# Second-layer attention of a two-layer transformer: heads in pairs on 64-row halves, two fp32r parts instead of three bf16 ones, masks as rows of the product

## The edit

Queries and keys are split into two fp32r parts; the four part-by-part products take 32 rows. The page mask becomes 24 further rows of queries and keys (eight tiles, three pages each), filled once per buffer, so that scores and maximum products come out masked; GpSimd's masking and the mask products are gone. With two rows for the maximum, a head needs 58 rows: the even heads of a pair lie on rows 0 to 63, the odd ones on rows 64 to 127. Maximum products go to two regions, a wide one of two banks (14 uses per unit) and a narrow one of one bank (12 uses), each used again when its last reduction is over. Value products are issued in blocks of two chunks, after every fourth slot. The multiplication by the reciprocal sums is one instruction per half, and the heads' buffer has another order of its axes.

```diff
-PARTS = 3
+PARTS = 2
...
-        part = [k.sb(f"p1_part{i}", [P, PARTS, SEQ], BF16) for i in range(2)]
+        part = [k.sb(f"p1_part{i}", [P, PARTS, SEQ], F32R) for i in range(2)]
...
-                        act.wait_ge(rest_done, b * 2 + i + 1)
-                        nc.scalar.copy(part[i][:, 1, :], rest[:]).then_inc(mid_done, 1)
...
-                        nc.vector.tensor_tensor(rest[:], t_cos[:], part[i][:, 0, :], ALU.subtract)\
-                            .then_inc(rest_done, 1)
-                        dve.wait_ge(mid_done, n + 1)
-                        nc.vector.tensor_tensor(part[i][:, 2, :], rest[:], part[i][:, 1, :], ALU.subtract)\
+                        nc.vector.tensor_tensor(part[i][:, 1, :], t_cos[:], part[i][:, 0, :].bitcast(F32), ALU.subtract)\
...
+    PAIRS_H = QUAD // 2
+    PRODUCTS = PARTS * PARTS * DH1
+    MASKS = TILES * (P // PAGE - 1)
+    ROWS = PRODUCTS + MASKS
     ROWS_M = ROWS + PARTS
+    BASE = P // 2
     SLOTS = 2 * NCH
-    RING = 6
-    PV_LAG = 2
+    RING = 8
+    ROUNDS = NCH // 2
+    BUFS = 3
+    WIDE, NARROW = 0, 1
...
+    wide_jobs = [("head pair", hp, t, c) for t, c in ((3, 0), (4, 0), (5, 0), (6, 0), (7, 0), (7, 1))
+                 for hp in range(PAIRS_H)] + [("all heads", None, t, c) for t, c in ((1, 0), (5, 1))]
+    narrow_jobs = [job for t, c in ((0, 0), (4, 1))
+                   for job in [("parity", h2, t, c) for h2 in range(2)]
+                   + [("head", (h2, hp), t + 2, c) for h2 in range(2) for hp in range(PAIRS_H)]]
+    W, N = iter(wide_jobs), iter(narrow_jobs)
+    early_jobs = [next(W if k == "w" else N) for k in "nwwnwwnn"]
+    rest_jobs = [next(W if k == "w" else N) for k in "wnwnwnwnwwnwnwnwnw"]
...
-        misc = k.ps("a1_misc", [P, BANKS, HALF])
+        wide_ps = k.ps("a1_wide", [P, 2, HALF])
+        narrow_ps = k.ps("a1_narrow", [P, HALF])
...
-        ST_DMAS = 2 * PARTS * PARTS + 1
-        DIAG = [i for i, (half, j, _, _) in enumerate(CHUNKS) if j // (TILES // 2) == half]
+        ST_DMAS = 4 * PARTS * PARTS + 1
+        M_DMAS = 2 * PARTS
...
+                rows = [of(src[which * PARTS + part].rearrange("(g hp h2 d) t -> g h2 d hp t", g=QUADS, hp=PAIRS_H, h2=2),
+                           quad) for part in range(PARTS)]
                 for a in range(PARTS):
-                    row0 = a * (PARTS * DH1)
                     for b in range(PARTS):
                         part = a if which == 0 else b
-                        rows = src[which * PARTS + part].rearrange("(g h d) t -> g d h t", g=QUADS, h=QUAD)
-                        sp.dma_start(st[b3][row0 + b * DH1:row0 + (b + 1) * DH1, :, :], of(rows, quad))\
-                            .then_inc(st_loaded[b3], 16)
+                        for h2 in range(2):
+                            row0 = BASE * h2 + (a * PARTS + b) * DH1
+                            sp.dma_start(st[b3][row0:row0 + DH1, :, :].bitcast(F32), rows[part][h2])\
+                                .then_inc(st_loaded[b3], 16)
...
-            for i in DIAG:
-                for hp in range(2):
-                    slot = 2 * i + hp
-                    kit.ge_apart(pool, exp_done, u * SLOTS + slot + 1)
-                    blk = prob[slot % RING][:, :, 0:P].rearrange("p h (g q) -> p h g q", q=PAGE)
-                    nc.gpsimd.affine_select(out=blk, in_=blk, compare_op=ALU.is_ge, fill=0.0, base=PAGE - 1,
-                                            pattern=[[0, 2], [PAGE, P // PAGE], [0, PAGE]], channel_multiplier=-1)\
-                        .then_inc(masked, 1)
+                    for h2 in range(2):
+                        row = BASE * h2 + ROWS + a
+                        sp.dma_start(q_st[bn][row:row + 1, :, :].bitcast(F32).rearrange("o hp (t c) -> o (hp t) c", c=P),
+                                     neg_part[h2 * (PAIRS_H * TILES):(h2 + 1) * (PAIRS_H * TILES), a, :].bitcast(F32))\
+                            .then_inc(m_stacked, 16)
...
-                    ge(act, pv_chunks, u * NCH + (s // 2 - RING // 2 + 1))
+                    if s % 4 == 0:
+                        ge(act, pv_pairs, u * ROUNDS + (s // 4 - RING // 4 + 1))
...
+            if s == 0:
+                pe.wait_ge(m_stacked, u * (16 * M_DMAS) + 16 * M_DMAS)
+            ge(pe, exp_done, u * SLOTS + s - 1)
+            for h2 in range(2):
+                mm = nc.tensor.matmul(score_ps[:, s % 2, h2, 0:width],
+                                      rows_of_head(k_st[b3], h2, ROWS_M)[:, hp, j * P:(j + 1) * P],
+                                      rows_of_head(q_st[b3], h2, ROWS_M)[:, hp, q0:q0 + width], start=True, stop=True)
+            mm.then_inc(scored, 1)
+        def pe_pv(pe, m, b3, pair):
+            pe.wait_ge(exp_done, m * SLOTS + 4 * pair + 4)
+            for i in (2 * pair, 2 * pair + 1):
+                half, j, width, _ = CHUNKS[i]
+                if j == 0:
+                    ge(pe, out_evac[1 - half], m + half)
+                last_j = max(c[1] for c in CHUNKS if c[0] == half)
+                for h in range(QUAD):
+                    slot = (2 * i + h // 2) % RING
+                    mm = nc.tensor.matmul(out_ps[h * V_COLS:(h + 1) * V_COLS, HALF - width:HALF],
+                                          v_st[b3][:, j, h, :], prob[slot][:, h % 2, 0:width],
+                                          start=j == 0, stop=j == last_j)
+            mm.then_inc(pv_pairs, 1)
...
+            back = back_to_same_region(u, at)
+            if back is not None:
+                ge(pe, free, number - (back - 1))
             if kind == "max":
-                ahead, h, t, c, key0, keys = arg
+                ahead, shape, which, t, c = arg
                 bn = (b3 + ahead) % BUFS
-                diagonal = key0 + keys == (t + 1) * P
-                mm = nc.tensor.matmul(misc[:, bank, 0:keys], q_st[bn][0:ROWS, h, t * P:(t + 1) * P],
-                                      k_st[bn][0:ROWS, h, key0:key0 + keys], start=True, stop=not diagonal)
-                if diagonal:
-                    mm = nc.tensor.matmul(misc[:, bank, keys - P:keys], identb[:], page_mask[:],
-                                          start=False, stop=True)
+                keys = keys_of(t, c)
+                def piece(to, h2, hp):
+                    return nc.tensor.matmul(to, rows_of_head(q_st[bn], h2, ROWS)[:, hp, t * P:(t + 1) * P],
+                                            rows_of_head(k_st[bn], h2, ROWS)[:, hp, c * HALF:c * HALF + keys],
+                                            start=True, stop=True)
+                if shape == "head pair":
+                    for h2 in range(2):
+                        mm = piece(wide_ps[:, h2, 0:keys], h2, which)
+                elif shape == "all heads":
+                    for hp in range(PAIRS_H):
+                        for h2 in range(2):
+                            mm = piece(wide_ps[:, h2, hp * keys:(hp + 1) * keys], h2, hp)
+                elif shape == "parity":
+                    for hp in range(PAIRS_H):
+                        mm = piece(narrow_ps[:, hp * keys:(hp + 1) * keys], which, hp)
+                else:
+                    mm = piece(narrow_ps[:, 0:keys], *which)
...
+                if s % 4 == 3:
+                    pair = s // 4 - 1
+                    m, c, bm = (u, pair, b3) if pair >= 0 else (u - 1, ROUNDS - 1, (b3 - 1) % BUFS)
...
+                    to, frm = m[:, c, :, which, t], wide_ps[:, :, 0:keys]
+                elif shape == "all heads":
+                    to, frm = m[:, c, :, :, t], wide_ps[:].rearrange("p a (b k) -> p a b k", b=PAIRS_H)
+                elif shape == "parity":
+                    to, frm = m[:, c, which, :, t], narrow_ps[:, 0:PAIRS_H * keys].rearrange("p (b k) -> p b k", b=PAIRS_H)
+                else:
+                    to, frm = m[:, c, which[0], which[1], t:t + 1], narrow_ps[:, 0:keys]
+                nc.vector.tensor_reduce(to, frm, AX_X, ALU.max).then_inc(free, 1)
...
-                nc.vector.tensor_tensor(neg_rest[:], neg[:], neg_part[:, 0, :], ALU.subtract).then_inc(rest_done, 1)
-                dve.wait_ge(rest_done, n + 1)
-                nc.vector.tensor_copy(neg_part[:, 1, :], neg_rest[:]).then_inc(mid_done, 1)
-                dve.wait_ge(mid_done, n + 1)
-                nc.vector.tensor_tensor(neg_part[:, 2, :], neg_rest[:], neg_part[:, 1, :], ALU.subtract)\
+                nc.vector.tensor_tensor(neg_part[:, 1, :], neg[:], neg_part[:, 0, :].bitcast(F32), ALU.subtract)\
...
-                for t in range(TILES // 2):
-                    rows = to[:, bass.ds(((m >> 2) & (BATCH - 1)) * SEQ + (arg * (TILES // 2) + t) * P + col0, QUAD * DH1)]
-                    ins = nc.vector.tensor_tensor(rows.rearrange("p (h d) -> p h d", d=DH1), turned[:, t, :, 0:DH1],
-                                                  rs[:, t, :].unsqueeze(2).to_broadcast([P, QUAD, DH1]), ALU.mult)
-                ins.then_inc(free, 1)
+                to = out[:].rearrange("p q t c -> p (q t c)")
```

(133 more changed lines are left out.)

121 lines of the change are left out of this document (47 added, 74 removed).

## What the kernel has to compute

```python
def _L1_attn_ref(x, wq, w_down, wk_up, wv_up, wo):      # B, T, E = 4, 1024, 128
    H, D = 16, 8
    q = (x @ wq).reshape(B, T, H, D)
    lat = x @ w_down
    k = (lat @ wk_up).reshape(B, T, H, D)
    v = (lat @ wv_up).reshape(B, T, H, D)
    q, k = _apply_rope(q, cos, sin), _apply_rope(k, cos, sin)
    scores = jnp.einsum('bqhd,bkhd->bhqk', q, k) * scale
    pages = jnp.arange(T) // 32
    allowed = pages[None, :] <= pages[:, None]
    scores = jnp.where(allowed[None, None], scores, jnp.finfo(scores.dtype).min)
    attn = jax.nn.softmax(scores, axis=-1)
    out = jnp.einsum('bhqk,bkhd->bqhd', attn, v).reshape(B, T, E)
    return out @ wo
```

## The kernel as it stood

| | |
|---|---|
| median of three runs | 2324.38 us (2316.33 to 2332.89) |
| the profiled execution's own time | 2334.71 us, span 2332.9 us |
| mean granted TensorE clock in it | 0.878 |
| busy: TensorE, VectorE, ScalarE, GpSimd | 1824.9, 1414.3, 1201.5, 497.7 us |
| DMA | 239.46 MB, mean 103 GB/s |

### Profiler output for the unedited kernel

How to read it: one execution, slowest core, us unless ns; L and a number is a source line. 1 busy time by engine, 2 the same in 40 slices (tenths; PEclk the granted TensorE clock), 3 DMA queues, 4 the chain that set the end, 5 groups by cost and what they waited for, 6 DMA issues and landing times. The chain is left out here.

```text
span 2332.9 us, 39770 instructions
## 1 busy us (share of the span) xinstructions
PE 1824.9 (78%) x11300; PEld 1121.2 (48%) x11300; DVE 1414.3 (61%) x2718; ACT 1201.5 (52%) x1688; POOL 497.7 (21%) x804
## 2 busy tenths in 40 slices
PE   1599999999999999525718369999999984508993
PEld 1466666666666666325713223333333334306993
DVE  4276776676776676623454467877887835403665
ACT  1487878787878787203412205555565561202441
POOL 0012111112111121134400101221222221371442
PEclk9999999999999999757956559989999996658997
DMA  4566665566665565501144432323322307110224
GB/s 165 145 146 159 158 160 144 142 146 158 158 159 143 142 148 124 125 24 54 56 169 138 150 83 38 60 36 54 59 50 43 58 3 152 35 51 22 61 61 127
DMA packets 158933, 239.46 MB, mean 103 GB/s; under 512 B 21691, under 2 KB 107932, under 8 KB 158205
## 3 DMA queue, kind: packets, MB, share of 16 engines
q1 hardware_dynamic: 148102, 222.90, 39.5%
q0 software_dynamic: 6592, 13.56, 1.7%
q10 hardware_dynamic: 4160, 2.10, 0.3%
HBM read 87.18 MB, written 50.17 MB: 59 GB/s over the span
## 5 line engine op out<-in xcount | busy, mean ns | idle before, releaser
L1012 ACT ACTIVATE a_p<-a_score 128x1024 f32<-128x1024 f32 (+3 forms) x384 | 300.9, 810 | 266.0 <-PE a_score L1029 262.4
L1118 DVE TENSOR_REDUCE a_mx<-a_misc 128x1 f32<-128x512 f32 (+3 forms) x768 | 377.1, 549 | 93.4 <-PE a_misc L1060 66.4
L438 ACT ACTIVATE a_p<-a_score 128x1024 f32<-128x1024 f32 (+3 forms) x384 | 290.7, 809 | 182.5 <-PE a_score L464 179.3
L1057 PE MATMUL a_misc<-a_k,a_q 72*128 72x512 bf16 (+3 forms) x768 | 254.9, 353 | 86.2 <-DMA a_v<-values 66.2
L464 PE MATMUL a_score<-a_q,a_kh 128*128 128x512 f32 (+3 forms) x768 | 275.1, 369 | 22.8 <-DMA a_q<-a_stage 19.3
L480 PE MATMUL a_out<-a_p,a_v 128*64 128x512 f32 (+3 forms) x1536 | 289.6, 498 | 0.0
L395 POOL TENSOR_SCALAR_AFFINE_SELECT a_p<-a_p 128x256 f32<-128x256 f32 x256 | 124.4, 517 | 719.2 <-ACT a_p L451 719.2
L451 ACT ACTIVATE a_p<-a_p 128x2560 f32<-128x2560 f32 (+1 forms) x128 | 274.6, 2145 | 1.1
L464 PE MATMUL a_score<-a_q,a_kl 128*128 128x512 f32 (+3 forms) x768 | 255.1, 349 | 0.0
L1029 PE MATMUL a_score<-a_q,a_k 128*128 128x512 bf16 (+3 forms) x768 | 238.0, 337 | 1.5 <-ACT a_p L1012 1.3
L610 DVE TENSOR_TENSOR a_part<-a_part,a_p 128x1024 f32<-128x1024 f32 (+3 forms) x256 | 224.0, 875 | 8.5 <-ACT a_p L451 1.8
(11 more groups left out here) (205 smaller groups left out, 2796.8 us busy)
## 6 DMA issues: line engine op xcount, KB each, us to landing
a_kh<-a_stage SPq DMA_DIRECT2D x128, 256.0 KB
a_kl<-a_stage SPq DMA_DIRECT2D x128, 256.0 KB
a_q<-a_stage SPq DMA_DIRECT2D x128, 256.0 KB
a_xt<-xt SPq DMA_DIRECT2D x32, 512.0 KB
a_q<-qk_parts SPq DMA_DIRECT2D x144, 64.0 KB
a_k<-qk_parts SPq DMA_DIRECT2D x144, 64.0 KB
values<-p_v SPq DMA_DIRECT2D x16, 512.0 KB, 5.3
a_v<-values SPq DMA_DIRECT2D x16, 512.0 KB
```

Source lines behind the costliest of these rows:

```text
L438: nc.scalar.activation(chunk_of(prob[p], c), score_ps[:, c % 2, :, 0:width], ACT.Tanh, scale=scale / clamp).then_inc(tanh_done, 1)
L1012: nc.scalar.activation(prob[s % RING][:, :, 0:width], score_ps[:, s % 2, :, 0:width], ACT.Exp, scale=scale).then_inc(exp_done, 1)
L1057: mm = nc.tensor.matmul(misc[:, bank, 0:keys], q_st[bn][0:ROWS, h, t * P:(t + 1) * P], k_st[bn][0:ROWS, h, key0:key0 + keys], start=True, ...
L1118: nc.vector.tensor_reduce(m[c][:, h, t:t + 1], misc[:, bank, 0:keys], AX_X, ALU.max).then_inc(free, 1)
```

## Measured

Change in run time: +3.8%.

| | median of 10 runs | range |
|---|---|---|
| before | 2320.43 us | 2313.85 to 2332.89 |
| changed | 2407.93 us | 2389.98 to 2421.98 |

The ratio is 1.0375, 95% interval 1.0343 to 1.0407: the change makes the kernel slower by about 87 us. The forecast was 2248 us.

A forecast was written before the change was run, and what follows sets the result against it. VectorE was to bound the group, though not alone: 24.3 us of work plus 5 to 6 us of stalls, about 30 us. Gains of 80, 6 and 5 us less 13 gave about 78 us: 2248 us, range 2200 to 2300.

The forecast's parts named there:

- the 78 us of gain: Whole kernel: 80 us over fourteen steady groups, 6 from first and last phases, 5 from the projection, less 13 at the start.
- VectorE's work per unit: Second-layer attention: reductions fall from 48 to 26, with fewer multiplies and a shorter split, so 28.7 becomes 24.3 us per group.
- Products of two heads on separate row halves: Second-layer attention, TensorE: expected to overlap, halving scores and most maximum products, some 7 us per group.
- The projection's shorter chain: Projection: its shorter chain was to give 5 us.
- The start: Start: was to cost 13 us, since mask rows queue behind two groups' loads.
- the stalls of a unit: Steady group: partly exposed wide-region refills and two-chunk blocks of nearly 2 us add 5 to 6 us to 24.3, about 30 us.
- The unit to start from: Second-layer attention before the change: sixteen head groups at about 35.7 us each, of which 5.7 us were to be saved.
- its shorter TensorE work: Second-layer attention: mask products gone, about 1.7 us per group; overlapped row halves, some 7 us per group.
- the fp32r type costs little: TensorE products: first-layer fp32r ones cost 369 ns, bf16 ones 337, so the type was to cost little.
- The clock: Second-layer attention: granted clock 0.95 to 0.98 before; its fall as TensorE's work thins was named only in the case against.
- The last unit and the first phase: First and last phases of the attention: together they were to give 6 us.
- The strongest case against: Halves don't overlap or clock falls, and every reduction waits with two regions: group 37 us, kernel 2350 us; slower by over 1%: 0.08.

## Afterwards

### Why the prediction was wrong

**The cause.** The kernel is slower because value products go out in blocks of two chunks. With that part alone put back to single chunks, the changed kernel takes 2331.19 us instead of 2407.93 and stands at 1.0024 (0.9998 to 1.0049) of the kernel before. With that part alone added to the kernel before, it takes 2403.52 us instead of 2327.01, a ratio of 1.0319 (1.0280 to 1.0359). TensorE works in order. A block of two 512-column chunks takes 1.7 to 1.9 us at 2.4 GHz, and in that time no score and no maximum product is made. Scores have two buffers and the maximum two regions, so ScalarE and VectorE run dry: 2.09 us and 1.58 us idle behind one block. Afterwards TensorE waits for them in its turn: 49.8 us for reductions of the wide region between 1400 and 1880 us. That explains the loss. It does not explain why the 78 us of gain that were forecast are missing even without the blocks; the steps below do in part.

**What was right, and the small terms.** VectorE's work per unit (a batch and four heads, sixteen in all) was forecast at 24.3 us, and the windows show 24.1 to 24.4 us in every steady unit but the first and the last. (The gain in it was overrated, 4.4 us against 2.5, since the same windows show 26.6 to 26.7 us in most units of the kernel before and not the 28.7 that the prediction added up from mean lengths.) Products of two heads on separate row halves do overlap: two 512-column products take 0.50 us in the timeline, where one alone took 0.38 us in the kernel before. The Trainium skill describes both sides of this. "TensorE: Matmul & The Clock Gate", section "Part 3: Packing small matmuls — row/col tiling", says that tiles in separate row groups run at the same time, and these records agree. "TensorEngine Tiling (Array Packing)", section "PSUM Bottleneck", says that "Tiling speeds up TensorE but not PSUM evacuation", and the trace agrees too: the reductions stay at 24 us a unit however fast the products are. The projection's shorter chain was forecast at 5 us; from the layer normalization to the attention stage it took 132.4 us instead of 146.8, a gain of 14.4, of which 10.3 are left at the stage's start since the stages ahead had run 4.2 us later in that execution. The start was forecast to cost 13 us and cost 15.7 (9.6 in the kernel with single chunks, which has the same transfers); the first product waits for the constant rows, which are issued behind two units' loads.

**The step that failed: the stalls of a unit.** The prediction added 5 to 6 us of stalls to 24.3 us of VectorE work and reached 30 us. The steady unit took 36.30 us, so the stalls are 12 us. The prediction had named both mechanisms, the refill of the wide region and the block that outlasts the queue, but counted the block as a part of a small sum. Its own numbers already spoke against that: one wide and one narrow reduction are 1.6 to 1.8 us of queued work, the block nearly 2 us, and there are six blocks in a unit. What it left out is that the block finds the queue half empty, since TensorE fills a region only when it gets to it in order (behind the block shown above VectorE had one reduction of 0.56 us), and that ScalarE starves as well. With single chunks the stalls fall to 9 us a unit (33.15 us), and in the one unit with the clock at 0.98 to 6.6 us (30.71 us for 24.14 us of work). The forecast of 30 us is near that unit, and near no unit of the kernel that was measured. The stalls also hold a wait that the prediction had no term for: TensorE waits for the transfers of a later unit, 18.2 us in the kernel before, 17.0 in the changed one and 21.9 with single chunks between 1400 and 1880 us. It is no cause of the loss.

**The unit to start from.** The prediction took 35.7 us for a unit of the kernel before. That spreads the first maximum phase over the units, though the gain in this phase was counted by itself as well; the steady unit takes 33.58 us, and 30.8 to 32.6 us at a granted 1.00. Of the 5.7 us that were to be saved in each of fourteen units, 2.1 us (30 us in all) were never there.

**The parts that were to give the gain.** With single chunks and three banks put back, so that mainly row halves, fp32r parts, mask rows, the shorter projection and the longer start are left, the kernel took 2368.64 us, 43 us more than the kernel before. Two regions then give back 37 us (2331.19), and 58 us where the blocks are kept. So what is left, with the parts from which the prediction took its shorter TensorE work, costs time as a whole; its premise that the fp32r type costs little was not tried alone.

**The clock.** The prediction took TensorE's level as given and kept a fall of it for the case against. The granted clock fell from 0.95 to 0.82 over the same 100 us (1600 to 1700). That is not the first cause: with blocks alone in the kernel before, units at a granted 1.00 took 33.6 to 36.7 us, against 30.8 to 32.6 us at 1.00 without them. But it makes each block dearer, 3.60 us at the lower level instead of 1.71 to 1.92. In the changed kernel two units at 0.95 took 34.1 and 34.2 us, the others, the first and the last two aside, had 0.79 to 0.91 and took 35.0 to 40.4 us; how much of its loss comes through the clock was not separated.

With single chunks the unit falls by 0.43 us only, 33.58 to 33.15, which is less than two executions can differ by, although VectorE has 2.5 us less to do and TensorE's products overlap. The granted clock of its windows is 0.83 to 0.93 in most units where most units of the kernel before have 0.91 to 1.00. That the clock takes the gain back is not shown: its two units at 0.97 and 0.98 took 31.5 and 30.7 us, hardly less than those of the kernel before at 1.00.

What TensorE did before the clock fell can be read in part. With blocks alone in the kernel before it fell seven times between 1409 and 1890 us, each time at a wait of 2.38 to 5.60 us for the transfers of a later unit; in the kernel before four of six falls came at such a wait (2.90 to 4.01 us). In the changed kernel it also fell without one, as between 1484 and 1490 us, where it was 0.50 with TensorE busy 5.43 us of 6.

**The last unit and the first phase.** They were forecast to give 6 us. The last unit lost 14.0 us (30.65 to 44.65) with no maximum work in it, which leaves only scores, exponentials and blocks. With single chunks it takes 31.65 us. Its granted clock was 0.81 in the changed kernel and 1.00 in the kernel before, so a part of the loss goes through the clock here too. The first phase lost 6.4 us: there VectorE waited 0.4 to 0.9 us for nearly every refill of the wide region. The granted clock was 0.50 in this phase, but so it was in the kernel before, with three banks.

**The strongest case against**, that the halves don't overlap or the clock falls, and that every reduction waits with two regions, was given as 37 us a unit and 2350 us. The unit came out at 36.3 us, but mainly by the blocks. The clock did fall, as this case said; the row halves do overlap, though, and going back to three banks cost 58 us more. The total was then higher than in that case, since the first and last phases lost as well.

**What stays open.** Why this form of product holds a lower clock was not settled. With single chunks and the heads of a pair on the same 58 rows, one product after the other, TensorE was busy 99.46 of 100 us and the granted clock was 0.50, and the kernel took 2712.37 us; with the halves overlapped it was 0.91 (both over 100 us in the steady stage). Rows and type were changed together (72 and 128 rows of bf16 before), and neither was tried alone. Nor was it tried whether scores with a third buffer would carry ScalarE over a block.

### What to carry to other kernels

On an engine that works in order, the longest run of one kind of work must be shorter than what the others have queued at that point, not than what their buffers hold; compare the two lengths before grouping work, and count the groups. Less work on every engine is no gain where all of them wait for each other: here each was busy less, and the time rose. When a change has several parts, take out the one that lengthens a run of one kind first, and add it alone to the old kernel: here the one gave back 77 us and the other cost 76. A gain per unit is taken from the time between units and not from the length of the stage over their number: 33.58 us against 35.7.

### What the hardware showed that was not expected

- A TensorE that is almost never idle stayed at 1.2 GHz: granted clock 0.50 at 99.46 us busy of 100, with 58-row fp32r products one after another beside the value products. With both row halves in use it was 0.91 at 86.52 us busy.
- Weight loads of fp32r operands took about twice as long as those of bf16: 212 ns in the mean for 58 rows by 128 columns in the changed kernel (180 to 190 ns where the granted clock was 1.00, 326 ns at 0.50), 101 ns for 128 by 128 in the kernel before. "TensorE: Matmul & The Clock Gate" of the Trainium skill, section "Weight-path perf modes — Fast Weight Load (FWL) and DoubleRow", has the fast load on when the number of weights is 128 and the type is not FP32; the two lengths agree with that if fp32r counts as FP32.
- The same unit of instructions took 30.3 us at a granted clock of 1.00 and 40.8 us at 0.66, in one execution.
